# Two attention passes of a graph kernel, run one group of tiles apart in one stage

**Trace summary.** One profiled execution on the slowest core, in us unless ns is written; L12 is line 12 of the kernel. 1 busy time (PEld: TensorE's weight loads), 2 busy tenths in 40 slices (PEclk: granted clock), 3 DMA queues, 4 the chain that ended last, 5 costly groups with the idle time before them and its releaser, 6 DMA issues. The chain is left out here.

```text
span 2880.5 us, 28920 instructions
## 1 busy us (share of the span) xinstructions
PE 801.9 (28%) x4791; PEld 479.3 (17%) x4791; DVE 1977.1 (69%) x8485; ACT 621.7 (22%) x2101; POOL 1236.6 (43%) x1371
## 2 busy tenths in 40 slices
PE   1205888898801100202020201400000000036744
PEld 0102333464401100202020200300000000013324
DVE  7847888655524888898989898545545454566775
ACT  0412323100001332344444441011111111100002
POOL 2030111250055662666666550377577777740003
PEclk9856888899955555556565655855555555568877
DMA  1001111254425121525272540334344455554510
GB/s 37 0 2 43 69 69 69 93 193 143 134 43 130 44 43 16 135 46 134 46 134 46 133 42 28 129 101 118 78 115 119 115 100 118 114 147 149 174 59 27
DMA packets 220094, 254.78 MB, mean 88 GB/s; under 512 B 93937, under 2 KB 179256, under 8 KB 219980
## 3 DMA queue, kind: packets, MB, share of 16 engines
q0 software_dynamic: 46128, 86.06, 15.8%
q1 hardware_dynamic: 148284, 128.16, 15.1%
q10 hardware_dynamic: 25568, 39.33, 3.8%
HBM read 181.45 MB, written 72.01 MB: 88 GB/s over the span
## 5 line engine op out<-in xcount | busy, mean ns | idle before, releaser
L1201 POOL DMA_INDIRECT rows<-m_tab,slot x502 | 488.8, 974 | 349.8 <-issue 247.3
L1201 POOL DMA_INDIRECT pair<-t_tab,slot x492 | 480.6, 977 | 187.4 <-issue 142.9
L695 PE MATMUL sum_ps<-split,adj 128*128 128x384 bf16 x1875 | 344.9, 350 | 22.4 <-DVEq L706 12.1
L1300 PE MATMUL acc<-attr_rows,hot 128*32 128x128 f32 x1000 | 80.0, 293 | 660.0 <-issue 383.6
L1336 ACT ACTIVATE us<-O,ab 128x128 f32<-128x128 f32 x492 | 155.7, 390 | 406.6 <-DVEq L1449 406.6
L695 PEld LDWEIGHTS sum_ps<-split,adj 128*128 128x128 bf16 x1875 | 195.7, 105 | 168.3 <-issue 61.6
L1924 DVE COPY small<-pair 128x40 f32<-128x40 f32 (+1 forms) x54 | 10.4, 193 | 298.3 <-DMA pair<-t_tab,slot 294.3
L1229 PE MATMUL acc<-zeros,ident 128*128 128x512 f32 x20 | 13.5, 763 | 710.6 <-issue 710.6
L1300 PEld LDWEIGHTS acc<-attr_rows,hot 128*32 128x32 f32 x1000 | 75.8, 118 | 664.1 <-issue 661.1
L930 DVE TENSOR_SCALAR key_hot<-iota_k,edge_col 128x275 bf16<-128x275 f16 x600 | 180.1, 300 | 0.0
L1311 ACT ACTIVATE dot_prod<-dot_prod 128x128 f32<-128x128 f32 x532 | 157.1, 296 | 86.4 <-DVE dot_prod L1368 86.4
(11 more groups left out here) (360 smaller groups left out, 2762.7 us busy)
## 6 DMA issues: line engine op xcount, KB each, us to landing
adj<-adj_tab SPq DMA_DIRECT2D x42, 800.0 KB, 4.3
attr_rows<-in_edge_attr_dram SPq DMA_DIRECT2D x100, 320.0 KB
kept_rows<-keep ACTq DMA_DIRECT2D x50, 640.0 KB
kept<-kept_rows SPq DMA_DIRECT2D x48, 640.0 KB
adj_tab<-adj SPq DMA_DIRECT2D x25, 800.0 KB, 3.3
rows<-m_tab,slot POOLq DMA_INDIRECT x502
pair<-t_tab,slot POOLq DMA_INDIRECT x492, 2.6
kept_scores<-small ACTq DMA_DIRECT2D x50, 40.0 KB
```

The costliest lines, as they stand in the source:

```text
L695: mm = pe.matmul(out, lhs[:, h, :], split[:, h].rearrange("p a d -> p (a d)"), start=h == 0, stop=h == NTILE - 1)
L1201: pool.indirect_dma_start(rows[q][:, k, :], None, table, bass.IndirectOffsetOnAxis(ap=slot[q][:, k:k + 1], axis=0)).then_inc(rows_in[q], 16)
L1300: mm = pe.matmul(acc[m * BLK:(m + 1) * BLK, g % 2, k * P:(k + 1) * P], hot32[:, k, m, c, :], attr_rows[:, k * QT + m, c, :], start=c == 0, ...
```

**Old kernel.**

| what | value |
| --- | --- |
| time, median of 3 | 2884.32 us (2877.21 to 2887.64) |
| profiled execution, its time | 2882.36 us |
| profiled execution, its span | 2880.5 us |
| busy: VectorE, GpSimd, TensorE, ScalarE | 1977.1, 1236.6, 801.9, 621.7 us |
| gathers `pair<-t_tab,slot`, GpSimd (L1201) | x492, 977 ns each, 480.6 us |
| landing of one such gather, median | 2.6 us |
| VectorE idle before the first step on a pair (L1924) | 298.3 us, 294.3 of it for the gathers |

**Task.**

```python
xt = jnp.einsum('ni,tio->tno', x, W)
xj = xt[et, src].reshape(-1, H, C)
xi = xt[et, dst].reshape(-1, H, C)
scores = leaky_relu(jnp.einsum('ehd,khd->ehk', concat([xi, xj]), att_vectors), 0.2)
alpha = jnp.einsum('ehk,k->eh', scores, pk)
seg = et * N + dst
m = segment_max(alpha, seg)
a = jnp.exp(alpha - m[seg])
denom = segment_sum(a, seg)
msg = (xj * (a / denom[seg])[..., None]).reshape(-1, H * C)
msg = msg * edge_importance[et][:, None]
out = segment_sum(msg, dst) + x @ W[0] + bias
```

**Modification.** The first and the second stage become one. In it each engine goes through the units in one common order: the first pass of group 0; then, for each next group g, a loop in which one unit of the second pass of group g-1 goes with one unit of the first pass of group g, as long as both have units; then what is left of either; then the sum of group g-1 is taken, and the maxima and sums of group g are made ready. The last group's second pass stands alone. On VectorE the second pass's steps are drawn one by one between the steps of the first pass. The loads have their own buffers. The gathers of edge attributes move behind the gathers of the first pass. The third stage is jumped over where it has no units.

```diff
-        for again in (False, True):
-            next_stage()
+            kept = [sb(f"kept{p}", [P, G2, D], F32, c1) for p in range(NPAIR)]
+            scored = [sb(f"scored{p}", [P, G2, SW], F32, c1) for p in range(NPAIR)]
...
+            def staggered(eng, first, second, start=None, after_first=None, after_second=None):
...
+                for g in range(1, NGRP + 1):
+                    here = 0 if g == 1 else g
+                    lo, up = pb[here], pb[here + 1]
+                    m = meet[g]
+                    if g < NGRP:
+                        mine = fb[g + 1] - fb[g]
+                        with eng.If(0 < m):
+                            with eng.Fori(0, m) as j:
+                                second(g - 1, nc.s_assert_within(lo + j, 0, CAP - 1), G, lambda *aside, g=g, j=j: first(
+                                    g, *first_at(g, j), *aside))
+                        with eng.If(m < mine):
+                            with eng.Fori(m, mine) as j:
+                                first(g, *first_at(g, j))
+                        with eng.If(m < up - lo):
+                            with eng.Fori(m, up - lo) as j:
+                                second(g - 1, nc.s_assert_within(lo + j, 0, CAP - 1), G, None)
...
+                    if after_second:
+                        after_second(g - 1, up)
+                    if g < NGRP:
+                        if after_first:
+                            after_first(g)
...
                 @block.gpsimd
                 def _(pool):
                     sweep(pool, lambda g, u, n, w, in_: gather_unit(
                         pool, u, n, t_rows, slot, rows, slots_in, rows_in, rows_free, marker))
+                    for t in range(NTILE):
+                        pool.indirect_dma_start(ATT[:, t, :], None, attr_tab,
+                                                bass.IndirectOffsetOnAxis(ap=node[:, t, 2:3], axis=0)
+                                                ).then_inc(attr_turned, 16)
+                    pool.wait_ge(attr_turned, 16 * NTILE)
...
                         def link(ins):
                             t = s.go(ins)
                             next(side, None)
+                            next(aside, None)
                             s.need(t)
...
-                    def body(g, u, n, w, in_):
-                        s.restart()
+                    def first(g, u, n, in_, aside=None):
+                        if aside is None:
+                            s.restart()
+                            aside = iter(())
                         for _ in score(g, u, n, in_, 0):
-                            pass
+                            next(aside, None)
                         for p in range(NPAIR):
-                            add_up(g, u, n, p, score(g, u, n, in_, p + 1) if p + 1 < NPAIR else iter(()))
+                            add_up(g, u, n, p, score(g, u, n, in_, p + 1) if p + 1 < NPAIR else iter(()), aside)
+                        for _ in aside:
+                            pass
...
+                    def second(g, u, n, also):
+                        s.restart()
+                        chains = zip_longest(*[pair(g, u, n, p) for p in range(NPAIR)])
+                        if also:
+                            also(chains)
+                        for _ in chains:
+                            pass
...
+            def beyond_cap(eng):
+                return eng.If(0 < bounds(eng, CB + NGRP, 1, [0], [hi[NGRP]])[0])
```

More of the change, by code:

```diff
@@ L175, in build_program @@
         hot16 = sb("hot16", [P, NTILE, P // BLK, CHUNKS, BLK], BF16)
-        UB, WB, FB, LONE, BB, CB, OV, OR = 0, 8, 16, 22, 24, 32, 50, 51
+        UB, WB, FB, LONE, BB, CB, OV, OR, MB = 0, 8, 16, 22, 24, 32, 50, 51, 52
         def bounds(eng, at, n, lo, hi):
@@ L517, in _ @@
                         s.link(dve.tensor_scalar(ctl[:, BB + 2:BB + 2 + NGRP], ctl[:, UB + 1:UB + 1 + NGRP], CAP, None, ALU.min))
+                        mine, kept_of = ci[:, 32:32 + NGRP], ci[:, 40:40 + NGRP + 1]
+                        s.go(dve.tensor_tensor(mine, ctl[:, UB + 1:UB + 1 + NGRP], ctl[:, UB:UB + NGRP], ALU.subtract))
+                        s.link(dve.tensor_tensor(kept_of, ctl[:, BB + 1:BB + 2 + NGRP], ctl[:, BB:BB + 1 + NGRP], ALU.subtract))
+                        s.link(dve.tensor_tensor(ctl[:, MB + 1:MB + 2], mine[:, 1:2], kept_of[:, 0:1], ALU.min))
+                        s.link(dve.tensor_tensor(ctl[:, MB + 2:MB + NGRP], mine[:, 2:NGRP], kept_of[:, 2:NGRP], ALU.min))
                         s.link(dve.tensor_scalar(ctl[:, CB:CB + NGRP + 1], ctl[:, UB:UB + NGRP + 1], CAP, None, ALU.max))
@@ L1841, in pair_memory @@
             return pairs, [pairs[q // 2][:, q % 2] for q in range(RB)], slot, slots_in, rows_in, rows_free, marker
-        next_stage()
[L1844 to L1877, removed]
-                    def body(g, u, n, w, in_):
[L1881 to L1962, removed]
-                            pass
-                    def body(g, u, n, w, in_):
-                        s.restart()
-                        for _ in score(g, u, n, in_, 0):
-                            pass
-                        for p in range(NPAIR):
-                            add_up(g, u, n, p, score(g, u, n, in_, p + 1) if p + 1 < NPAIR else iter(()))
-                    sweep(dve, body)
-                    s.restart()
-                    s.link(dve.tensor_copy(MX[:, :, :, 0, :], MAX[:]))
-                    s.link(dve.tensor_scalar(MAX[:], DEN[:], 0.0, None, ALU.is_equal))
-                    s.link(TT(DEN[:], DEN[:], MAX[:], ALU.add))
-                    s.link(dve.reciprocal(DEN[:], DEN[:]))
-                    s.link(TT(MX[:, :, :, 1, :], DEN[:],
-                              imp[:].unsqueeze(1).unsqueeze(3).to_broadcast([P, NTILE, T, H]), ALU.mult))
@@ L2003, in weights @@
             s.need(t)
-        attr_turned = gather_sem("attr_turned")
-        for again in (False, True):
-            next_stage()
-            with ExitStack() as c1:
-                if again:
-                    pairs, rows, slot, slots_in, rows_in, rows_free, marker = pair_memory(c1, TW)
-                    sc = sb("sc", [P, G2, HK], F32, c1)
-                    al = sb("al", [P, G2, H], F32, c1)
-                else:
-                    pairs = [sb(f"kept{p}", [P, G2, D], F32, c1) for p in range(NPAIR)]
-                    small = [sb(f"kept_small{p}", [P, G2, SW], F32, c1) for p in range(NPAIR)]
-                    kept_in, small_in, kept_free, small_free = (
-                        [sem(f"{name}{p}", c1) for p in range(NPAIR)]
-                        for name in ("kept_in", "small_in", "kept_free", "small_free"))
-                prod = [sb(f"wprod{i}", [P, G2, T, HK], F32, c1) for i in range(2)]
-                sel = [sb(f"sel{i}", [P, G2, 2 * H], F32, c1) for i in range(2)]
-                wgt = [sb(f"wgt{i}", [P, G2, H], F32, c1) for i in range(2)]
-                wrow = [sb(f"wrow{i}", [P, G2, D], F32, c1) for i in range(2)]
-                acc = psum("acc", [P, 2, 1024], c1)
-                own, exp_in, exp_out, weighted, added, closed, summed = (
-                    sem(n, c1) for n in ("own", "exp_in", "exp_out", "weighted", "added", "closed", "summed"))
-                if again:
-                    parts = [[(CB + g, G)] for g in range(NGRP)]
-                    hi = [max(n - CAP, 0) for n in unit_hi]
-                else:
-                    parts = [[(BB, G), (BB + 1, 1)]] + [[(BB + 1 + g, G)] for g in range(1, NGRP)]
@@ L2035, in build_program @@
                     hi = [min(n, CAP) for n in (unit_hi[0], *unit_hi[1:2], *unit_hi[1:])]
-                def part_bounds(eng):
-                    return bounds(eng, parts[0][0][0], len(hi), [0] * len(hi), hi)
-                def each_unit(eng, body, after=None, before=None):
-                    pb = part_bounds(eng)
+                    pb = bounds(pe, BB, len(hi), [0] * len(hi), hi)
                     for g in range(NGRP):
-                        if before:
-                            before(g)
-                        for at, n in parts[g]:
-                            at -= parts[0][0][0]
-                            with eng.If(pb[at] < pb[at + 1]):
-                                with eng.Fori(pb[at], pb[at + 1]) as u:
-                                    body(g, u, n)
-                        if after:
-                            after(g, pb[at + 1])
@@ new lines, in _ @@
+                        clear(g)
+                        for at, n in (((0, G), (1, 1)) if g == 0 else ((g + 1, G),)):
+                            with pe.If(pb[at] < pb[at + 1]):
+                                with pe.Fori(pb[at], pb[at + 1]) as u:
+                                    for p in range(NPAIR):
+                                        pe.wait_ge(weighted, u * NPAIR + (p + 1))
+                                        add_pair(pe, acc[:, g % 2, :], wrow[p], n).then_inc(added, 1)
```

(200 more changed lines are left out.)

242 lines of the change are left out of this document (134 added, 108 removed).

**After the run.** Faster: a run takes 3.8% less time than it did.

| | before | after |
| --- | --- | --- |
| time, median | 2882.20 us (4 runs) | 2772.12 us (4 runs, 2768.38 to 2775.27) |
| ratio, 95% interval | | 0.9617 [0.9595, 0.9639] |
| span of the profiled execution | 2880.5 us | 2770.1 us |

The change made the kernel 110 us faster. Where it went is read from three views of the kernel after. First, instructions by line (busy time and mean, then idle time of the engine before them, with what ended it); the lines have moved, L1206 is the gather.

The account below looks back on a forecast made before the run. The first pass was taken as bound by GpSimd's gathers, the second by VectorE's own chain. Saving 190 us less 55 us in paired units and 23 us at group ends gave net 112 us: 2773 us, range 2725 to 2825.

Parts of the forecast that it names:

- Main cause: Second pass on VectorE: some 18 of 24 full units find a partner in the gather-bound first pass, where VectorE is half idle.
- Where the stretch is bound: First pass: bound by GpSimd's gathers, 977 ns each, 142.9 us of issue, about 25 us per unit of 20.
- What goes away: Behind the first pass: 235 us less about 45 us for the last group's four units, start and final sum; saves 190 us.
- What comes back inside a paired unit: First pair's scoring grows from 4.6 to about 12 us, delaying its release; cycle 29.5 us, 3 us more, 18 times: 55 us.
- The starting point: Today's unit cycle in the first pass, traced as 26.4 us from one unit's first pair to the next.
- What comes back at group ends: Unmatched first-group units (two full, three narrow), four sums and split normalisation cost 20 to 25 us, partly hidden behind gathers.
- The sum: Whole kernel: 190 us saved less costs of 55 and 23 us, net 112 us.
- The other side: Paired units: extra kept-row loads push landing past 12 us, units take 37 us or more, about 2900 us; slower 0.04.

**Why the prediction was right in its time and wrong in its costs.**

The prediction was 2773 us and the measured time 2772.12 us, a gain of 110 us. The saving and its cause were right; of the two costs set against it, one was too large and had part of its mechanism wrong, the other was too small, and that they nearly cancelled was luck. A unit below is 20 gathers into two pairs of buffers, ten gathers each.

**Main cause: right.** The kernel became faster because 18 of the 24 full units of the second pass now run on VectorE in the time in which it would wait for gathers. From the last step of the first pass to the last sum took 235.3 us and takes 36.8 us. With the stages merged but the units not paired, the kernel took 2851.4 us against 2772.1 us, so the pairing is worth 79 us and the rest of the change, merged stages and the third stage jumped over, some 24 to 31 us.

**Where the stretch is bound: right.** The first pass is bound by GpSimd issuing 492 gathers, about 25 us for a unit of 20, with VectorE half idle. That held after the change: "issue" before the gathers stayed at 143 us, and VectorE still waits 217.7 us for rows.

**What goes away: right.** The prediction counted 235 us less 45 us for the last group's four units and the final sum, 190 us. The four units, the sum and the change of stage take 42.5 us (2627.4 to 2669.8). The guess that 18 units find a partner held: 5, 5, 4 and 4. Where the units without one stand was guessed wrong: not two full ones in the first group, but one there and one in the third.

**What comes back inside a paired unit: this step failed.** The prediction said that all second-pass steps fit into the first pair's scoring, that it becomes about 12 us long, that only then is the pair free for gathers, and that a unit's cycle (issue, 3 to 6 us of landing, scoring) so becomes 29.5 us, 3 us more than before in each of 18 units, 55 us. The steps did fit there, and the scoring became 11 us long (from 2100.19 until just before the gather at 2111.45 in one unit). But the rows landed sooner, after a median of 2.8 us, so that the cycle through one pair was 26.6 us (2100.19 to 2126.77), about what GpSimd needed for the unit in any case: 25 us, and more with the longer gathers told below. The starting point was off as well: the 26.4 us taken for a unit of before hold a wait of 10.6 us for one late landing, and other units there took 25.2 to 25.9 us.

So the release came nearly in time: in the paired units GpSimd waited for it 1.2 us in three of them and 12.0 us in a fourth, behind one late landing, 15.5 us in all. When the whole second-pass unit was moved behind the release, the time was 2768.3 us against 2772.1 us, no difference beyond the intervals, where this term would have given back some 50 us. Beside it stood a cost that the prediction did not have: the gathers themselves became longer, 1024 ns against 977 ns, 23.1 us in all. A gather that starts during VectorE's multiplication of rows by weights lasts until that is done. With a one-input operation of the same length in its place, which leaves the weights out, the gathers took 972 ns and the kernel 2749.0 us. Paired units away from group ends and late landings took 26.9 to 28.5 us from first gather to first gather, some 2 us more than before.

The longer gathers also hid late releases, as each unit that meets two such multiplications took some 1.8 us more to reach the next one: with the one-input operation, GpSimd waited for a release inside paired units nine times, 24.5 us, instead of four times, 15.5 us. The Trainium skill states the rule in "SBUF — State Buffer", section "Who interferes with whom": a VectorE instruction with two SBUF inputs contends with a GpSimd instruction that reads SBUF. By that rule a gather, which reads its indices (`slot`) from SBUF, is held up by the multiplication; the trace agrees, with 25.3 us on 39 gathers.

**What comes back at group ends: right in kind, mis-sized.** The prediction gave 20 to 25 us to units without a partner, the sums and the split normalisation. GpSimd waited 24.35, 4.96 and 14.76 us there, 44 us. The first wait, read from the timeline of the changed kernel:

```profile
2202.68 0.23 DVE L2135 TENSOR_TENSOR DEN<-DEN,ex 128x80 f32<-128x80 f32 x1
...
2229.88 0.82 DVE L2188 TENSOR_TENSOR RES<-RES,acc 128x640 f32<-128x640 f32 x1 [1.91 <-PE acc L1878]
...
2233.64 0.18 DVE L2097 COPY small<-pair 128x40 f32<-128x40 f32 x1 [1.03 <-DVE MX L2181]
...
2244.89 0.95 POOL L1206 DMA_INDIRECT pair<-t_tab,slot  x1 [24.35 <-DVEq L2104]
```

VectorE ends the last paired unit at 2202.9, works on one full and three narrow units without a partner, the sum and the normalisation until 2233.6, and needs 11 us more to score the pair that lay ready. Only the gathers into the two pairs cover any of these 42 us, 17 us of them.

**The sum.** Predicted costs were 55 and 23 us, together 78 us. Up to the last step of the first pass, 81.7 us came back: 2.1 us before the first gather, 73.9 us between the first and the last, 5.7 us behind it. The parts read from the trace are 44 us at group ends, 15.5 us of late releases less the 6.5 us of such waits that were there before, 23 us of longer gathers and the 5.7 us behind the last gather, 82 us; they leave out the 2.1 us of a later start and small differences among the other waits, which cancel it. So the total came out by luck: a term too large by some 40 us, one too small by some 20 us and one that was missing (23 us) nearly cancelled.

**The other side.** Landings over 12 us in every unit, from the added loads, did not come: the median landing is 2.8 us against 2.6 us. Single late ones came, as before the change: the longest took 19.5 us against 13.9 us.

**What to carry to other kernels.**

When one engine waits for another's gathers, second work may be laid into the wait; the coarsest way was enough here, one loop that holds a unit of each, and the order of the steps inside brought nothing. What costs is the work that finds no partner, at the ends of the groups, for there the gathers run dry; count it as the time of that work, plus the time until the first buffer is given back, less what is in flight. Before laying work beside GpSimd's gathers, look at VectorE's long operations with two inputs in SBUF: here each held up the gather that started in its midst.

**What the runs showed of the hardware that was not expected.**

A gather that starts while VectorE runs an operation with both inputs in SBUF takes longer by what is left of that operation, less 0.12 us: 1.30 us left made it 1.18 us longer, 0.79 us left made it 0.67 us longer. It was there before the change in small: a gather that began within the 0.57 us product of the scores (0.51 us left) took 0.38 us more. A gather that was under way before the operation began was not held up (0.03 us at most). Where the two began within 0.03 us of one another it went either way: the gather took 0.95 us and the operation 0.04 to 0.05 us longer (0.40 for 0.36 us, 0.88 for 0.83 us), or the gather was held as above (0.55 us left, 0.43 us more). A reduction of 1.49 us, with one input, did not lengthen a gather that began within it (0.93 us left, 0.01 us more), and an add with its second input in PSUM did not either (0.32 and 0.28 us left, at most 0.01 us more).
